# Layer norm, linear attention and a ternary FFN gate on eight cores: the residual add goes from VectorE to GpSimd

### What is the reference?

```python
# x: (16, 2048, 1024) float32
xn = layernorm(x)
s = decayed_linear_attention(xn)     # low-rank weights: basis @ coeffs.T
h = bit_linear(xn, w1)               # 1024 -> 4096; int8 rows, ternary weights
h = silu(depthwise_conv1d(h) + b)    # 3 taps along the sequence
g = silu(bit_linear(h, w2))          # 4096 -> 1024, rows of h quantised again
x = x + s * g                        # the add at the end is the residual
```

### What does the change do?

The function `add_res` goes from VectorE's program to GpSimd's, with the same operands and the same semaphores, at the same steps 1 and 9, behind the copy of the left edge.

```diff
-        def add_res(i, tl):                        # in vector_program
-            k = 2 * i + tl
-            v.wait_ge(S["xr"], 16 * (k + 1))
-            v.wait_ge(S["sx"], 2 * k + 2)
-            v.tensor_tensor(out=g[:, :], in0=g[:, :], in1=xres[:, :],
-                            op=ALU.add).then_inc(S["fin"], 1)
...
-                if m in (1, 9) and 0 <= p - 3 < NG:
-                    add_res(p - 3, m // 8)
...
+        def add_res(i, tl):                        # in gpsimd_program
+            k = 2 * i + tl
+            gp.wait_ge(S["xr"], 16 * (k + 1))
+            gp.wait_ge(S["sx"], 2 * k + 2)
+            gp.tensor_tensor(out=g[:, :], in0=g[:, :], in1=xres[:, :],
+                            op=ALU.add).then_inc(S["fin"], 1)
...
                 if 1 <= p <= NG and m % 2 == 1:
                     left_edge(p - 1, m // 2)
+                if m in (1, 9) and 0 <= p - 3 < NG:
+                    add_res(p - 3, m // 8)
```

### What did one profiled run look like?

The page is one execution under the profiler, slowest core; times in us unless marked ns, Lnnn a source line. Parts: engine busy times, 40 slices in busy tenths (PEclk is TensorE's granted clock), DMA queues, the critical chain, the costliest instruction groups (busy, mean ns, idle before and its releaser), DMA issues.

```text
span 1324.9 us, 24842 instructions; the slowest of 8 cores (1315.6 to 1324.9 us)
## 1 busy us (share of the span) xinstructions
PE 1147.1 (87%) x8282; PEld 798.2 (60%) x8282; DVE 978.5 (74%) x1550; ACT 709.9 (54%) x1161; POOL 177.3 (13%) x385
## 2 busy tenths in 40 slices
PE   0135577589999999999999999999999999999887
PEld 0023465457676767767676767676767677766443
DVE  3878759796878777786869696868687777757763
ACT  1247879756464656464646455464646465444530
POOL 0000903020202011020201020202020100000000
PEclk9998788789999999999999999999999999999999
DMA  8836813501020101110110101110102000100112
GB/s 235 258 138 222 279 74 130 204 29 65 6 74 19 65 33 65 33 65 32 52 47 33 65 33 65 33 64 33 65 1 72 26 33 33 34 32 33 64 43 70
DMA packets 23453, 97.95 MB, mean 74 GB/s; under 512 B 2848, under 2 KB 5536, under 8 KB 17952
## 3 DMA queue, kind: packets, MB, share of 16 engines
q1 hardware_dynamic: 23328, 96.35, 21.8%
HBM read 79.56 MB, written 16.78 MB: 73 GB/s over the span
## 4 chain that ended last, share of the span: by engine, by line
PE 64%; DVE 16%; issue 8%; DMA 4%; ACT 4%; SPq 1%; POOL 1%; DVEq 1%; ACTq 0%; POOLq 0%
PE psB L335 13%; PE psE L374 13%; PE psF L374 13%; PE psA L335 13%; PE psC L360 4%; PE psD L360 3%; DVE sb_bst L562 3%; DVE sb_qs L722 2%; DMA sb_raw<-w1r 2%; DMA sb_raw<-w2r 2%; DVE sb_raw L540 1%; ACT sb_raw L851 1%; DVE sb_h L653 1%; DVE sb_h L540 1%; DVE sb_yv L670 1%
## 5 line engine op out<-in xcount | busy, mean ns | idle before, releaser
L374 PE MATMUL psE<-sb_w2q,sb_h 128*128 128x512 fp8e4 x1024 | 388.0, 379 | 12.4 <-DVE sb_h L540 6.4
L374 PE MATMUL psF<-sb_w2q,sb_h 128*128 128x512 fp8e4 x1024 | 388.0, 379 | 0.0
L335 PE MATMUL psA<-sb_xqT,sb_w1q 128*128 128x256 bf16 x2048 | 257.0, 281 | 22.6 <-DVE sb_w1q L540 18.5
L335 PE MATMUL psB<-sb_xqT,sb_w1q 128*128 128x256 bf16 x2048 | 254.7, 279 | 21.1 <-DVE sb_w1q L540 16.5
L335 PEld LDWEIGHTS psA<-sb_xqT,sb_w1q 128*128 128x128 fp8e4 x2048 | 205.5, 101 | 77.1 <-issue 25.5
L335 PEld LDWEIGHTS psB<-sb_xqT,sb_w1q 128*128 128x128 fp8e4 x2048 | 204.3, 100 | 74.5 <-issue 23.2
L910 ACT ACTIVATE sb_h<-psC,sb_convb 128x256 f16<-128x256 f32 x192 | 80.8, 475 | 178.8 <-PE psC L360 178.5
L910 ACT ACTIVATE sb_h<-psD,sb_convb 128x256 f16<-128x256 f32 x192 | 80.7, 473 | 175.4 <-PE psD L360 174.3
L374 PEld LDWEIGHTS psE<-sb_w2q,sb_h 128*128 128x128 f16 x1024 | 100.3, 98 | 115.3 <-issue 18.9
L722 DVE TENSOR_TENSOR sb_qs<-sb_h,sb_rb 128x1024 f32<-128x1024 f16 x128 | 156.2, 1220 | 17.0 <-ACT sb_rb L851 9.5
L374 PEld LDWEIGHTS psF<-sb_w2q,sb_h 128*128 128x128 f16 x1024 | 100.3, 98 | 97.5
(11 more groups left out here) (134 smaller groups left out, 1316.6 us busy)
## 6 DMA issues: line engine op xcount, KB each, us to landing
sb_raw<-w2r SPq DMA_DIRECT2D x26, 1024.0 KB, 6.2
sb_xin<-x SPq DMA_DIRECT2D x16, 1024.0 KB, 5.0
sb_raw<-w1r SPq DMA_DIRECT2D x16, 1024.0 KB, 17.3
sb_xres<-x SPq DMA_DIRECT2D x32, 512.0 KB, 4.3
out<-sb_g SPq DMA_DIRECT2D x32, 512.0 KB, 2.9
sb_basis_f<-basis SPq DMA_DIRECT2D x1, 512.0 KB, 9.0
sb_basisT_f<-basisT SPq DMA_DIRECT2D x1, 512.0 KB, 8.9
sb_coef_f<-qc SPq DMA_DIRECT2D x1, 128.0 KB, 3.4
```

The costliest lines, as they stand in the source:

```text
L335: mm = t.matmul(out=psAB[m % 2][:, cc * 256:(cc + 1) * 256], lhsT=w1q[:, 2 * m + cc, dk, :], rhs=xqT[p % 2][:, dk, :], start=(dk == 0), st ...
L374: mm = t.matmul(out=bank[:, 0:512], lhsT=ring[i % 3][:, c, 1 + tl * 128: 129 + tl * 128], rhs=w2q[:, c, o:o + 512], start=(c == 0), stop=( ...
```

### What were the times without the change?

| | before |
|---|---|
| median of 3 runs | 1324.03 us (1322.68 to 1324.22) |
| profiled execution | 1326.51 us, span of its slowest core 1324.9 us |
| spans of the 8 cores | 1315.6 to 1324.9 us |
| TensorE busy | 1147.1 us, 87% of the span |
| VectorE busy | 978.5 us, 74% |
| ScalarE busy | 709.9 us, 54% |
| GpSimd busy | 177.3 us, 13% |

### Did it help?

About level: a run takes 0.3% more time than it did.

The changed kernel takes 1327.33 us (median of 8 runs, 1326.92 to 1330.26), the kernel before 1324.06 us in the same comparison. The ratio is 1.003, with a 95% interval of 1.0019 to 1.0041: 3.3 us lost, by the interval 2.5 to 5.4 us. Some executions (two of 25 of the kernel before in the comparison for the experiments, 1353 and 1378 us) ran longer at a lower granted TensorE clock on one die; all medians and ratios in this document are of the others. The profiled execution took 1327.03 us, its slowest core spans 1325.5 us.

A forecast was written before the change was run, and what follows sets the result against it. The prediction took TensorE to set the pace once the pipeline is full, with VectorE on the path in the drain. 1.9 us lost at the end against 1.1 to 2.3 us won gave about zero: 1324.2 us, between 1321.3 and 1327.5.

The forecast's parts named there:

- The steady phases neither gain nor lose: Full pipeline: TensorE sets the pace, so nearly all of the 39 us of adds leaving VectorE is off the path; no gain.
- The drain gives back 1.1 to 2.3 us: Drain: adds near 1249 and at 1288.89 us sit in VectorE's back-to-back quantising; moving them wins 1.1 to 2.3 us.
- the way to the other side: Both engines slow each other in SBUF; GpSimd's add takes 5 us, holding drain quantising: about 1328 us; slower given 0.18.
- The last add costs 1.6 to 2 us: Program end: the last add, overlapped by nothing before the store, takes an estimated 2.83 us on GpSimd; 1.6 to 2 lost.
- GpSimd has room, the edge copies and the stores are not delayed: Between left-edge copies 7 to 8 us apart, a 3 us add delays none; the store is due some 35 us later.
- About 1324 us, most likely within 0.2%: Whole kernel: 1324.2 us predicted; chance 0.66 within 0.2%, 0.16 faster, 0.18 slower.

### Why was the prediction wrong?

**Main cause: in the drain, GpSimd's add holds VectorE longer than the add cost VectorE.** A 128x1024 float32 add took VectorE 1.225 us. On GpSimd it takes 2.34 us, and while it runs VectorE's quantising multiply, which reads both its inputs (the activations h and the row of multipliers rb) from SBUF, stands still: 3.18 us instead of 1.22 in two places of the drain (the last 90 us, in which the pipeline empties), where this multiply sets the pace. The first place saves 1.21 us and the second 0.95 us by the add that is gone, and each pays 1.96 us of holding; the stages there became 0.75 and 1.02 us longer. The last add, with nothing beside it, adds 1.12 us. Sum 2.9 us; measured 3.3 us (1327.33 against 1324.06 us, ratio 1.003, 1.0019 to 1.0041). With these three adds back on VectorE and 29 left on GpSimd the ratio to the kernel before is 1.0001 (0.9991 to 1.001), and two stretches of the trace are those of before: from the first to the last gate multiply (VectorE's product of gate and attention output, a pair for each of 32 half-groups of 128 rows) 1000.9 us against 1002.6 in the changed kernel, and the tail behind it 5.0 us against 6.15. With only the two adds of the drain back and the last one left on GpSimd, the ratio is 1.0011 (1.0001 to 1.0022): the stretch is that of before, and the tail alone keeps its extra 1.1 us.

The Trainium skill, page "SBUF — State Buffer", section "Who interferes with whom", says that VectorE and GpSimd share one pair of SBUF ports under an exclusive lock, which a VectorE operation needs when it has two inputs in SBUF (against a GpSimd operation that reads SBUF) or runs in a 2-port mode, and that the one that comes second blocks fully. The traces agree where they touch it: the two-input multiply is held until the add's end (1287.37 by its own length, the add ends at 1287.51), the same multiply with its row of multipliers put in PSUM is not (1.22 us), and a reduction with one input is not (1.22 us during an add). A tensor_scalar with one input in SBUF, 0.69 us alone, is held too (1.44 us); whether it runs in a 2-port mode no run here shows, so the cause of this hold stays open.

Point by point:

- *The steady phases neither gain nor lose.* Right, and by the reason given: TensorE sets the pace there. From the first gate multiply to the 28th half-group it is 925.45 us before and 925.46 after. VectorE is held there too (2.58 us for one multiply at 780 us), but it has slack: it is busy 52.5 of the 70 us from 775 to 845.
- *The drain gives back 1.1 to 2.3 us, as two adds leave VectorE's path.* This is the step that failed. The place and the 1.1 us per add were right, but the sum treated the engines as independent: work taken off VectorE was counted as time given back to it, and what GpSimd's add does to VectorE meanwhile was put at nothing, without a reason. The two places measured a loss of 1.77 us (0.75 + 1.02). That VectorE and GpSimd could hold each other had been named only as the way to the other side, put at 2 to 3 us in the drain and 2 us at the end with a GpSimd add of 5 us. The kind of event was right; the add itself takes only 2.34 us, 2.66 where VectorE's tensor_scalar is running as it starts.
- *The last add costs 1.6 to 2 us.* Right in kind, too large: 1.12 us. The estimate of 2.83 us for the add, scaled from a GpSimd multiply of 128x768 at 2.119 us, was too high; the add is 2.34 us, and the handover to the store is no slower (0.07 us from its end at 1322.51 to the issue at 1322.58).
- *GpSimd has room, the edge copies and the stores are not delayed.* Borne out: the adds fit between the copies, and no stage but the two of the drain and the tail became longer.
- *About 1324 us, most likely within 0.2%.* The time came out at 1327.33 us, slower beyond the measurement's uncertainty. That it still lies inside the range, 0.2 us under its upper bound of 1327.5, owes nothing to the sum, which had the sign of the drain wrong.

### What carries over to other kernels?

Before moving an elementwise operation from VectorE to GpSimd, look at what VectorE runs while GpSimd would work: in this kernel an operation with both inputs in SBUF, and a tensor_scalar from float32 to float16 in SBUF, stood until GpSimd was done. Here 39.2 us of adds left VectorE and its busy time fell by 6.6 us. By these runs the move has a chance only where VectorE is on the path and meanwhile runs one-input reductions or operations with an input in PSUM, and none at the very end, where GpSimd's 2.34 us replace 1.23 us; no kernel here became faster by it beyond the noise. The Trainium skill, page "Perfetto Trace Analysis", section "Optimizing Scalar/DVE Operations", warns that offloading between these two might not help, and the 3.3 us lost here agree. Read the drain by itself: the same holds cost nothing in the steady phases and 0.75 and 1.02 us net in two places of the drain.

### What was unexpected?

- Held time shows as a longer busy time, not as a wait: VectorE's quantising multiply (L722) rose from 1220 to 1425 ns on average and the view of waits puts no wait of VectorE down to GpSimd. A group of instructions that nobody touched and that grew is the sign to look for.
- The hold goes both ways: GpSimd's add takes 2.34 us alone and 2.66 us where VectorE's tensor_scalar is running as it starts (1284.62 to 1285.31, the add from 1284.85). In both directions the held operation's own length fits if it starts anew at most 0.15 us before the recorded end of the other: 1285.17 for this add, 1287.37 for the multiply held by it until 1287.51. So the price of such a meeting can be worked out from two starts and two lengths.
- Taking the second input of the multiply to PSUM frees the multiply (1.22 us) but not the tensor_scalar behind it, which then takes 1.32 to 1.44 us; 1.38 of the 3.9 us that the two multiplies no longer stand go to the next operation in line.
